# A shared expert's down product as three products of high and low parts

## The diff under test

The shared down weights and the shared hidden rows are split as the routed experts' weights are. ScalarE writes the high parts of `swd` in two halves and of `shT` for each sequence into two buffers; GpSimd subtracts for the low parts. VectorE clears the unused 64 partitions of the last chunk. A shared down product becomes 18 float32r matmuls in place of 6 of float32. The order of work is written anew on all engines, also in the attention; of that only the part from the shared experts on is shown.

```diff
-        ctx_sb = sb("ctx_sb", [P, B, MC, D])
+        ctx_sb, shT_lo, shT, xg_more = same_place(
+            [("ctx_sb", [P, B, MC, D], F32)], [("shT_lo", [P, SC, T], F32R)],
+            [("shT", [P, SC, T], F32), ("xg_more", [P, (XRING - RING) * D], F32)])
...
+        SH = SC // 2
+        wq_sb, wc_sb, wqT, wcT, wkvT, gw_sb, kv_room, best1, avT, keys, qT, _, swd_hi_b, wd_hi, hidT_hi, hidT_lo = same_place(
             [("wq_sb", [P, DC, D], F32), ("wc_sb", [P, DC, D], F32), ("wqT", [P, DC, D], F32), ("wcT", [P, DC, D], F32),
              ("wkvT", [P, DC, P + DH], F32),
              ("gw_sb", [E, D], F32), ("kv_room", [P, DC * M + D], F32), ("best1", [L, D], F32),
              ("avT", [P, HPG, L], F32), ("keys", [P, HPG, L], F32), ("qT", [P, DC, T], F32)],
+            [("below_b", [P, E, IC, D], F32), ("swd_hi_b", [P, SH, D], F32R)],
...
-        hn_hi, hn_lo, attn_both, wg_hi, xgT_hi, xgT_lo, g_silu, *y_sb = same_place(
+        hn_hi, hn_lo, attn_both, _, swd_hi_a, wg_hi, xgT_hi, xgT_lo, g_silu, *y_sb = same_place(
             [("hn_hi", [P, DC, T], F32R), ("hn_lo", [P, DC, T], F32R), ("attn_both", [P, 2 * H * L], F32)],
+            [("below_a", [P, E * DC * I + 2 * DC * P + I], F32), ("swd_hi_a", [P, SH, D], F32R)],
...
-        swd_sb = sb("swd_sb", [P, SC, D])
+        swd_sb, swd_lo = same_place([("swd_sb", [P, SC, D], F32)], [("swd_lo", [P, SC, D], F32R)])
...
-        xn2 = sb("xn2", [L, B, D])
+        sh_hi, xn2_room = same_place([("sh_hi", [P, 2, SC, L], F32R)], [("xn2_room", [P, B, D], F32)])
+        xn2 = xn2_room[0:L, :, :]
...
+            def low_shared_down(g):
+                pool.wait_ge(swd_hi_ready, g + 1)
+                if g == 0:
+                    nc.gpsimd.tensor_tensor(swd_lo[:, 0:SH, :], swd_sb[:, 0:SH, :], swd_hi_a[:, :, :], ALU.subtract).then_inc(swd_split, 1)
+                else:
+                    nc.gpsimd.tensor_tensor(swd_lo[:, SH:SC, :], swd_sb[:, SH:SC, :], swd_hi_b[:, :, :], ALU.subtract).then_inc(swd_split, 1)
+
+            def low_hidden(b):
+                pool.wait_ge(sh_hi_ready, b + 1)
+                of_b = slice(b * L, (b + 1) * L)
+                nc.gpsimd.tensor_tensor(shT_lo[:, :, of_b], shT[:, :, of_b], sh_hi[:, b % 2, :, :], ALU.subtract).then_inc(sh_split, 1)
...
+            low_shared_down(0)
+            low_shared_down(1)
+            low_hidden(0)
+            low_hidden(1)
+            low_hidden(2)
+            pool.wait_ge(rows_ready, 1)
+            pool.wait_ge(xn2_stored, 16 * B)
+            gather(0)
+            low_hidden(3)
+            gather(1)
+            gather(2)
+            low_hidden(4)
+            low_hidden(5)
+            low_hidden(6)
+            low_hidden(7)
...
             def shared_down(b):
 
-                for c, (c0, w) in enumerate(SCH):
-                    at = chunk_at(c)
-                    last = mm(bank(DOWN_BANK[b % len(DOWN_BANK)], L, D), shT[at, c, b * L:(b + 1) * L], swd_sb[at, c, :],
-                              start=c == 0, stop=c == SC - 1, tile_position=(at.start, 0))
+                pe.wait_ge(swd_split, 2)
+                pe.wait_ge(sh_split, b + 1)
+                of_b = slice(b * L, (b + 1) * L)
+                for m in range(3):
+                    for c in range(SC):
+                        at = chunk_at(c)
+                        h_part = shT_lo[at, c, of_b] if m == 2 else sh_hi[at, b % 2, c, :]
+                        w_part = swd_lo[at, c, :] if m == 1 else (swd_hi_a, swd_hi_b)[c // SH][at, c % SH, :]
+                        last = mm(bank(DOWN_BANK[b % len(DOWN_BANK)], L, D), h_part, w_part, start=m == 0 and c == 0,
+                                  stop=m == 2 and c == SC - 1, tile_position=(at.start, 0))
                 last.then_inc(sh_down_ps, 1)
...
             shared_up(9, 0)
             pe.wait_ge(hot2_ready, 1)
             shared_down(0)
-            row_table()
-            pe.wait_ge(sh_hid_ready, 7)
-            shared_up(8, 1)
-            pe.wait_ge(sh_hid_ready, 8)
-            shared_up(9, 1)
             pe.wait_ge(sh_silu_ready, 9)
             shared_up(10, 0)
             pe.wait_ge(sh_silu_ready, 10)
             shared_up(11, 0)
+            pe.wait_ge(sh_hid_ready, 7)
+            shared_up(8, 1)
+            row_table()
+            shared_down(1)
+            pe.wait_ge(sh_hid_ready, 8)
+            shared_up(9, 1)
             pe.wait_ge(sh_hid_ready, 9)
             shared_up(10, 1)
-            shared_down(1)
-            pe.wait_ge(sh_silu_ready, 11)
-            rows_transpose(0, 0, 0)
             pe.wait_ge(rows_ready, 1)
             shared_down(2)
             pe.wait_ge(x3_ready, 1)
             shared_down(3)
             pe.wait_ge(x3_ready, 2)
-            pe.wait_ge(sh_hid_ready, 12)
             shared_down(4)
             pe.wait_ge(x3_ready, 3)
             shared_down(5)
+            pe.wait_ge(sh_silu_ready, 11)
+            rows_transpose(0, 0, 0)
             pe.wait_ge(x3_ready, 4)
             shared_down(6)
...
+            def high_shared_down(g):
+                if g == 0:
+                    act.wait_ge(shared_w_landed, SHARED_W)
+                    for ec in range(DC):
+                        act.wait_ge(avT_ps[ec], B)
+                    copy(swd_hi_a[:, :, :], swd_sb[:, 0:SH, :]).then_inc(swd_hi_ready, 1)
+                else:
+                    act.wait_ge(gate_ps, 1)
+                    act.wait_ge(hn_split, B)
+                    act.wait_ge(padded, 1)
+                    copy(swd_hi_b[:, :, :], swd_sb[:, SH:SC, :]).then_inc(swd_hi_ready, 1)
+
+            def high_hidden(b):
+                act.wait_ge(sh_hid_ready, SC * (b // (B // 2) + 1))
+                if b == 0:
+                    act.wait_ge(xn2_stored, 16 * B)
+                if b >= 2:
+                    act.wait_ge(sh_down_ps, b - 1)
+                copy(sh_hi[:, b % 2, :, :], shT[:, :, b * L:(b + 1) * L]).then_inc(sh_hi_ready, 1)
...
+            high_shared_down(0)
+            take_hnT(7)
             shared_silu(3)
             shared_silu(4)
-            take_hnT(7)
             high_down(0)
             high_down(1)
+            high_down(2)
+            high_shared_down(1)
             shared_silu(5)
-            high_down(2)
             shared_silu(6)
+            high_hidden(0)
+            high_hidden(1)
+            high_down(3)
             shared_silu(7)
-            high_down(3)
-            shared_silu(8)
             high_down(4)
             high_down(5)
             high_down(6)
+            shared_silu(8)
             high_down(7)
             shared_silu(9)
-            shared_silu(10)
+            high_hidden(2)
             high_up(0)
-            shared_silu(11)
             high_up(1)
             high_up(2)
             high_up(3)
             high_up(4)
+            high_hidden(3)
+            shared_silu(10)
+            shared_silu(11)
+            high_up(5)
+            high_up(6)
             high_gate(0)
+            high_hidden(4)
             high_gate(1)
+            high_hidden(5)
+            high_gate(2)
+            high_gate(3)
+            high_gate(4)
+            high_hidden(6)
+            high_gate(5)
+            high_hidden(7)
+            high_up(7)
+            high_gate(6)
             take_rowsT(0)
-            high_gate(2)
-            high_up(5)
-            high_gate(3)
-            high_up(6)
-            high_gate(4)
-            high_up(7)
-            high_gate(5)
-            high_gate(6)
             high_gate(7)
...
+            V.memset(swd_sb[0:LAST_AT, SC - 1, :], 0.0)
...
+                if both:
+                    V.memset(shT[0:LAST_AT, SC - 1, n // SC * HALF:(n // SC + 1) * HALF], 0.0)
...
             shared_hid(0)
-            shared_hid(1)
             normalise(7)
             residual(6)
+            shared_hid(1)
+            residual(7)
             shared_hid(2)
-            residual(7)
             shared_hid(3)
+            pick_experts()
             shared_hid(4)
-            pick_experts()
+            low_down(0)
             shared_hid(5)
+            place_rows()
+            low_down(1)
             shared_hid(6)
-            place_rows()
             shared_hid(7)
+            low_down(2)
             rows_hot()
             tiles_experts()
+            low_down(3)
+            shared_hid(8)
+            low_up(0)
             tiles_rows()
-            shared_hid(8)
+            low_up(1)
             add_shared(0)
             shared_hid(9)
-            low_up(0)
+            low_up(2)
             shared_hid(10)
-            low_up(1)
             shared_hid(11)
-            low_up(2)
-            low_down(0)
+            add_shared(1)
             low_up(3)
             low_gate(0)
-            add_shared(1)
             add_shared(2)
-            low_down(1)
+            low_down(4)
+            low_up(4)
             low_gate(1)
-            low_up(4)
             add_shared(3)
             low_gate(2)
-            low_down(2)
```

(252 more changed lines are left out.)

49 lines of the change are left out of this document (11 added, 38 removed).

## The program it belongs to

```python
def _L0_xattn_ref(q, kv, Wq, Wkv, Wc):                 # 8 x 112 tokens of 256, 375 context rows each
    qp = jnp.einsum('bld,ed->ble', q, Wq)
    scores = jnp.einsum('bld,bmd->blm', qp, kv)
    idx = jnp.argmax(scores, axis=-1)
    mem = jnp.take_along_axis(kv, idx[..., None], axis=1)
    ...                                                # 16 heads of attention over mem, then Wc
def _L0_ffn_ref(x, gate_w, wg, wu, wd, swg, swu, swd):
    ...                                                # top 2 of 8 experts for each token, xf: 896 x 256
    hg = jnp.einsum('th,ehi->eti', xf, wg)
    hu = jnp.einsum('th,ehi->eti', xf, wu)
    eo = jnp.einsum('eti,eih->eth', jax.nn.silu(hg) * hu, wd)
    y = jnp.einsum('te,eth->th', wdense, eo)
    shared = jax.nn.silu(xf @ swg) * (xf @ swu) @ swd  # swg, swu: 256 x 704, swd: 704 x 256
    return (y + shared).reshape(B, S, H)
x = x + _L0_xattn_ref(_layernorm(x, axis=-1), ctx_1024, L0_xattn_Wq, L0_xattn_Wkv, L0_xattn_Wc)
x = x + _L0_ffn_ref(_layernorm(x, axis=-1), ...)
```

## The kernel as it stood

| | |
|---|---|
| median of three runs | 243.57 us |
| the profiled execution's own time | 245.57 us |
| its span | 243.8 us |
| PE busy | 220.4 us (90%) |
| DVE busy | 161.4 us (66%) |
| ACT busy | 112.3 us (46%) |
| POOL busy | 91.7 us (38%) |
| mean granted TensorE clock | 0.967 |

### One profiled run, no edit

The page is one execution under the profiler, slowest core; times in us unless marked ns, Lnnn a source line. Parts: engine busy times, 40 slices in busy tenths (PEclk is TensorE's granted clock), DMA queues, the critical chain, the costliest instruction groups (busy, mean ns, idle before and its releaser), DMA issues.

```text
span 243.8 us, 4505 instructions
## 1 busy us (share of the span) xinstructions
PE 220.4 (90%) x1485; PEld 180.1 (74%) x1486; DVE 161.4 (66%) x358; ACT 112.3 (46%) x206; POOL 91.7 (38%) x124
## 2 busy tenths in 40 slices
PE   7899999999999999999899998999999999998000
PEld 7675756774775778999696666999999999998000
DVE  5655887898799392559738999565555546554563
ACT  2552657565665778346419901333433333344020
POOL 5232013896535306540064000156555655333130
PEclk9999999999999999999999999999999999999655
DMA  6924668759293600000023000021222222100375
GB/s 188 256 70 148 173 229 271 225 199 300 83 332 113 198 0 19 23 19 0 3 65 87 0 0 3 0 82 62 72 73 71 74 59 73 46 0 0 95 210 151
DMA packets 20227, 24.81 MB, mean 102 GB/s; under 512 B 2671, under 2 KB 18319, under 8 KB 20208
## 3 DMA queue, kind: packets, MB, share of 16 engines
q1 hardware_dynamic: 17024, 18.32, 24.3%
q0 software_dynamic: 2400, 5.51, 7.5%
q10 hardware_dynamic: 784, 0.72, 1.1%
HBM read 20.87 MB, written 4.59 MB: 104 GB/s over the span
## 4 chain that ended last, share of the span: by engine, by line
PE 74%; DVE 15%; DMA 5%; issue 2%; SPq 1%; ACT 1%; DVEq 0%; POOLq 0%; ACTq 0%
PE ps L581 17%; PE ps L777 16%; PE ps L800 9%; PE ps L717 8%; PE ps L651 6%; PE ps L626 4%; PE ps L667 3%; PE ps L687 3%; PE ps L611 3%; DVE wg_lo L1580 3%; DVE wd_lo L1572 2%; DVE wu_lo L1576 2%; DMA wg_sb<-expert_rows 2%; DMA x_all<-in_x 2%; PE ps L640 2%
## 5 line engine op out<-in xcount | busy, mean ns | idle before, releaser
L554 POOL DMA_INDIRECT expert_rows<-y_sb,put_at x21 | 21.1, 1005 | 57.1 <-DVE y_sb L1564 57.1
L745 PE MATMUL ps<-swd_sb,ctx_sb 128*112 128x256 f32 (+1 forms) x96 | 23.7, 392 | 1.3 <-DVE attn_both L1527 1.0
L1548 DVE TENSOR_TENSOR hid<-ps,g_silu 128x352 f32<-128x352 f32 x21 | 11.0, 525 | 18.5 <-PE ps L777 18.5
L745 PEld LDWEIGHTS ps<-swd_sb,ctx_sb 128*112 128x112 f32 (+1 forms) x96 | 15.7, 176 | 8.8 <-issue 4.1
L1446 DVE TENSOR_REDUCE logit_max<-ps 112x8 f32<-112x896 f32 x16 | 17.4, 1088 | 5.1 <-PE ps L651 5.1
L1109 ACT ACTIVATE hidT_hi<-ps 128x384 fp32r<-128x384 f32 x21 | 10.3, 493 | 21.9 <-PE ps L581 21.9
L1109 ACT ACTIVATE attn_both<-ps 112x896 f32<-112x896 f32 (+2 forms) x22 | 16.7, 780 | 7.9 <-PE ps L581 7.9
L547 POOL DMA_INDIRECT xg<-normed_tokens,get_at x12 | 11.7, 977 | 19.9 <-DVE get_at L1543 16.1
L1214 ACT ACTIVATE g_silu<-ps 128x352 f32<-128x352 f32 x21 | 9.8, 464 | 19.8 <-PE ps L777 19.8
L1447 DVE TENSOR_TENSOR attn_both<-ps,logit_max 112x896 f32<-112x896 f32 x16 | 17.5, 1092 | 0.5
L1557 DVE TENSOR_TENSOR hidT_lo<-ps,hidT_hi 128x384 fp32r<-128x384 f32 x21 | 11.7, 558 | 8.2 <-ACT hidT_hi L1109 8.2
(11 more groups left out here) (186 smaller groups left out, 554.6 us busy)
## 6 DMA issues: line engine op xcount, KB each, us to landing
wg_sb<-in_L_ffn_wg SPq DMA_DIRECT2D x8, 352.0 KB, 3.9
wu_sb<-in_L_ffn_wu SPq DMA_DIRECT2D x8, 352.0 KB, 4.5
ctx_sb<-in_ctx SPq DMA_DIRECT2D x8, 256.0 KB
wd_sb<-in_L_ffn_wd SPq DMA_DIRECT2D x8, 256.0 KB, 4.5
ctx_sb<-in_ctx SPq DMA_DIRECT2D x8, 119.0 KB
normed_tokens<-xn SPq DMA_DIRECT2D x8, 112.0 KB, 2.5
wg_sb<-expert_rows SPq DMA_DIRECT2D x8, 112.0 KB, 3.7
out<-xn SPq DMA_DIRECT2D x8, 112.0 KB, 2.0
```

Source lines behind the costliest of these rows:

```text
L554: pool.indirect_dma_start(out=y_dram[:, :], out_offset=bass.IndirectOffsetOnAxis(ap=put_at[:, i:i + 1], axis=0), in_=y_sb[i % RING][:, :], ...
L745: last = mm(bank(DOWN_BANK[b % len(DOWN_BANK)], L, D), shT[at, c, b * L:(b + 1) * L], swd_sb[at, c, :], start=c == 0, stop=c == SC - 1, ti ...
```

## Timing with the edit

New time over old: 1.1179, so slower.

The changed kernel takes 272.45 us, the median of four runs (270.82 to 274.57), against 243.96 us before: a ratio of 1.1179, 95% interval 1.1072 to 1.1287. The prediction had the right side and a sixth of the size. Where runs of one kernel lie more than 1.5% apart, comparisons go by the shorter ones.

A forecast was written before the change was run, and what follows sets the result against it. TensorE and VectorE were taken to share the path between 107 and 152 us. The hidden product would come 2.7 us later by VectorE, about 6.2 by TensorE with full stalls; 4.5 was taken, giving 248.0 us, range 242.5 to 252.0.

The forecast's parts named there:

- fit into idle time: Between 107 and 152 us, ScalarE's and GpSimd's new copies were to fit into those engines' idle time; no time was added.
- three low parts moved ahead of the row masks: Ahead of the first down product: three wd low parts, 0.95 us each, delay it to about 120.5 us, 2.5 us later.
- no saving in the products: Shared down products: 0.86 us less each, but meeting the half chunk three times gives 3.2 us if nothing hides it.
- its sum with both in full: Start of the tile loop: with full stalls, six down products of 3.2 us behind the row table, about 6.2 us later.
- With two down products ahead of the last shared up product: Before wu_hi: two down products instead of one come first, so wu_hi starts at about 131.5 us without stalls.
- With full stalls: Before the tile loop: TensorE sets the hidden product by six down products of 3.2 us, about 6.2 us later.
- The other side: First down product not held back, stalls hidden behind loads: VectorE's stretch 3.5 us shorter, to 240 us; chance of faster 0.19.

## Review

### Why the prediction was right in its side and wrong in its size

I forecast slower, 248.0 us with a range of 242.5 to 252.0; the kernel takes 272.45 us, 28.5 more than before. The step that failed most is the clock: the sum priced every product at full clock, so half clock was a term put at nothing, and in the profiled execution it cost about 14.4 us, added up below. A step ahead of it failed too: GpSimd's new subtractions were taken to fit into idle time, and they held VectorE back by 3.9 us before the first down product. What the forecast gave as reasons for slower, three low parts moved ahead of the row masks and no saving in the products, was there, but its sum with both in full came to 6.2 us.

**The main cause.** The new shared down product takes its six chunks of hidden rows three times, so it meets the half chunk of 64 partitions three times and changes TensorE's rows six times. That alone undoes the saving at full clock, 3.10 us for a product against 3.02 before. Behind two waits of TensorE, 5.5 us for VectorE's row masks and 2.8 us for its row table, the granted clock was 0.5 in place of 1.0 for some 9 and 23 us, in which a product took 5.5 us. With the last chunk taken as all 128 partitions, and nothing else changed, the kernel took 260.05 us: 12.4 of the 28.5. A product then took 2.22 us at full clock, and the half clock ended within about 4 us of the second wait. That it is the waits which bring the clock down is shown by keeping TensorE busy with transpositions through both, and changing nothing else: products with their changes of rows took 3.10 and 3.28 us at a clock of 1.0 up to a third wait, and the kernel took 263.86 us (269.79 in a second run).

**The second cause.** The low parts that the change puts on GpSimd hold back VectorE's two-operand work. Replacing these subtractions by clears, which read nothing and leave the low parts out, on top of the 128 partitions, gave 251.97 us, another 8.1. Some 3.9 of these, counted from the gate's logits, come ahead of the first down product, where VectorE's instructions are short again. The rest comes behind it, where TensorE had waited 5.8 us for GpSimd's subtractions and then waited 0.6; there a clear is also shorter by itself (0.66 us against 1.63 for a subtraction with VectorE idle), and the two were not separated. Putting VectorE's row masks ahead of the low parts of wd and its row table ahead of those of wu, on top of both, gave 246.08 us, another 5.9. Together that is 26.4 of the 28.5, in this order of edits. Taken alone, the clears gave 263.33 us (268.46 in a second run), 9.1 less, and VectorE's other order 269.36, 3.1 less instead of 5.9. The traces show how the causes meet: a late VectorE or GpSimd makes TensorE wait, in the wait or up to 2.2 us behind it the clock falls, and the products with row changes then run at the low clock.

Point by point:

- That the half chunk would take the saving, 3.2 us a product if nothing hides the changes of rows, was right: 3.10 us measured at full clock. The Trainium skill, TensorEngine Tiling (Array Packing), Key Properties, says that a change of the tiling mode drains TensorE; the trace agrees, 0.61 us for three loads with the half chunk in them against 0.39 without, and 2.22 us for a product without changes.
- The first down product was to wait until about 120.5 us, for three moved low parts. The three low parts did delay it, but it came at 127.99 us. 3.9 us of the miss are two places where VectorE stood until GpSimd was done (2.2 us for a low part of 0.87 in the chain, 2.92 for two slot products of 0.37). Most of the rest is the gate's logits, ready at 110.18 instead of 107.55 us, in part scatter.
- ScalarE's and GpSimd's new copies were to fit into idle time. This is the step that failed first. GpSimd had the time, but not by itself: with its subtractions turned into clears the same VectorE instructions took 0.94 and 0.36 us. The Trainium skill, SBUF — State Buffer, Who interferes with whom, states that a VectorE instruction with two SBUF inputs contends with a GpSimd instruction that reads SBUF, and that the order of issue decides which of them blocks; the trace agrees, GpSimd's pair began 0.42 us ahead of VectorE's, which ended 0.08 us behind it.
- With two down products ahead of the last shared up product, wu_hi, the high part of the experts' up weights, was to start at about 131.5 us. It came at 145.45. The order was read rightly, but the sum used durations at full clock. From the first product to wu_hi took 17.46 us instead of 9.80: 3.10 the second product and 4.4 the half clock (5.53 against 3.10, and 18 shared up matmuls in 5.68 against 3.71, by the 0.206 us of each before).
- With full stalls TensorE was to set the hidden product, which starts the tile loop, about 6.2 us later. TensorE did set it, but 27.98 us later. The clock was no term of the sum at all. The first four of the six products behind the row table took 21.91 us at half clock where 12.4 were due at 3.10 each. All half clock together cost about 14.4 us: 2.4 and 2.0 at the first product and the shared up products behind it, 9.5 at these four and 0.5 at the last two (6.69 against 6.20).
- The other side (four low parts moved into idle time, 3.5 us gained) did not occur even with the causes taken away: with the three edits together the tile loop started at 152.85 us against 151.65.

Left open: the gate's logits were ready at 107.0 to 110.8 us in seven profiles of one attention order, and at 107.55 in the one of before; whether that order costs time by itself was not tried. Nor was it tried which of the copies or the order makes up the last 2.1 us. With all three edits the chain runs through ScalarE from 130.22 to 134.82 us, so its copies did not all fit into idle time; what that costs is not shown.

### What to carry to other kernels

Before splitting a float32 product into several one-pass (float32r) products, make its chunks whole. With zeros on both sides, which the change already had from VectorE (two clears of 0.43 us for the hidden rows, one of 0.27 for the weights), 0.9 us of 3.1 were saved at full clock. Work moved to an idle GpSimd was not free here, since VectorE had two-input work from SBUF at the same time; look at which instructions would overlap. Where a change makes TensorE wait for several us, price what follows at half clock too: a product of 18 matmuls came to 2.16 us by the 0.12 us of one in the experts' dense loop, and behind a wait it took 5.5.

### What the runs showed of the hardware that I had not expected

The granted clock was 1.0 or 0.5 in every stretch that held no change. Behind the wait for the row table, products with row changes ran at 0.5 for 23 us in the changed kernel and for 36 in one execution with GpSimd's subtractions turned into clears, with TensorE busy nearly throughout; in the first the rise followed a transposition of 0.62 us and part of a further product. With whole chunks TensorE did the same products and the clock was back within about 4 us. In the kernel before, its float32 products of 3.02 us, with two row changes each, held 1.0 from 118 to 148 us; there was no wait of more than 1.4 us ahead of them.

GpSimd also pays for the contention: in the changed kernel its subtraction for one sequence took 1.63 us with VectorE idle and 3.45 while VectorE subtracted low parts.
